# A two-layer transformer kernel: the second attention goes batch by batch, and the first batch's projection, norm and routing are issued between the second batch's units

### Which function is being tuned?

```python
# second attention: 16 heads x 2 maps, head size 8 (differential attention), not causal
p1 = softmax(einsum('bthd,bshd->bhts', q1, k1) * scaling)
p2 = softmax(einsum('bthd,bshd->bhts', q2, k2) * scaling)
attn = p1 @ v - lambda_full * (p2 @ v)                        # per head
attn = attn * rsqrt(mean(attn * attn, -1) + eps) * subln_weight * (1 - LAMBDA_INIT)
x = x + attn.reshape(B, T, 256) @ Wo.T
# second feed-forward: layer norm of x, then
scores = softmax(xn @ gate_w.T); top_w, top_i = top_k(scores, 6)     # 32 experts, 256 slots each
y = sum over the chosen experts of top_w * (silu(xn @ w1) * (xn @ w3)) @ w2
out = x + y + (silu(xn @ sw1) * (xn @ sw3)) @ sw2                    # shared expert
```

### What was edited?

1. Units go batch by batch: units 0 to 7 are batch 0, units 8 to 15 batch 1 (projections, stores and loads of the split parts follow that order). The loops are written out.
2. Once batch 0's units are done, its root mean square, output projection, residual, norm, logits, choice of experts and positions are issued piece by piece between the parts of units 9 to 15, by `post_first(u, j)` on TensorE, VectorE and ScalarE (u the unit, j its quarter). They all go through one PSUM bank, `SIDE = 5`. The row scores go round two banks (3 and 4) instead of three, and run 28 blocks ahead of the scores instead of 32.
3. The squares for the head norm are taken per unit, by GpSimd, and summed per unit by VectorE (`head_sums`); only the last two units are squared by VectorE at the end.
4. After the last unit only batch 1's chain is left (`post1`). `place(1, 0)`, which gives batch 0's tokens their slots and lets the scatters begin, stands on VectorE behind the last unit's squares and its inverse root mean square.
5. The scatter's source rows and the routing's work tiles move to the room of the last four experts' first weights, which are loaded anew at the start of the expert loop (both layers). The shared expert's weights are loaded once the last unit's V is staged, instead of after the projections, and its first two products are issued ahead of `shared(1)`.

Layout, weights and the transfers:

```diff
-        SRC = take(stack_mem, T * ROW).rearrange("p (t r) -> p t r", t=T)
...
+        ROUTE = (NE - NB) * C * 2 * INTER
+        at[0] = ROUTE
+        SRC = take(W13, T * ROW).rearrange("p (t r) -> p t r", t=T)
...
-        RING = [(start + x) % 3 for start in (0, 1, 2, 1) for x in range(16)]
-        LAST = [next(k for k in range(1, 8) if RING[y - k] == RING[y]) for y in range(64)]
+        AHEAD = 28
+        UNITS = 16
...
+                sp.dma_start(W13[:, ROUTE:], d["w13"][:, ROUTE:]).then_inc(S["w13_tail"], 16)
...
+            for h in range(2):
+                store_half(1, 1, h)
             max_rows(1, 1)
             for b in range(B):
-                parts_stored(1, b, 1)
+                for h in range(2):
+                    if b + h:
+                        parts_stored(1, b, h)
...
+                sp.wait_ge(S["u1_scores"], 16 * u + 16)
+                load_unit(u + 4)
+                max_rows(u + 2, (u + 2) % 4)
             max_rows(14, 2)
             max_rows(15, 3)
-            for b in range(B):
-                sp.wait_ge(S[f"wo_psum{b}"], 4)
+            sp.wait_ge(S["u1_va"], UNITS)
```

TensorE:

```diff
             def post1():
-                ln_transposes(5, 0)
-                route_logits(1, 0)
-                turn_logits(1, 0)
-                positions(1, 0)
-                ln_transposes(5, 1)
+                for i in range(2):
+                    transpose_pair(6, 1, i, S["att_ready1"], i + 1, 4 + i)
+                for i in range(2):
+                    out_pair(1, 1, i)
+                first_half(1, 1)
+                for i in range(2):
+                    ln_pair(5, 1, i, 4 + i)
                 route_logits(1, 1)
...
-                def row_scores(w, slot, i4, x, start=False):
-                    i, m = x // MU, x % MU
+                def row_scores(z):
+                    w, x = z // 16, z % 16
+                    slot = w % 4
                     if x == 0:
-                        pe.wait_ge(stk[slot], STACK * ((4 if slot >= 2 else 0) + i4 + 1))
-                    y = 16 * slot + x
-                    if not (start and y < LAST[y]):
-                        pe.wait_ge(S["u1_maxed"], 16 * w + x - LAST[y] + 1)
-                    mm(PS[:, 3 + RING[y], :], QS[slot][0:96, m, i * P:(i + 1) * P], KS[slot][0:96, m, :],
+                        pe.wait_ge(stk[slot], STACK * ((4 if slot >= 2 else 0) + w // 4 + 1))
+                    if z >= 2:
+                        pe.wait_ge(S["u1_maxed"], z - 1)
+                    mm(PS[:, 3 + z % 2, :], QS[slot][0:96, x % MU, x // MU * P:(x // MU + 1) * P], KS[slot][0:96, x % MU, :],
                        start=True, stop=True).then_inc(S["u1_max"], 1)
...
+                def post_first(u, j):
+                    if (u, j) == (11, 0):
+                        transpose_pair(6, 0, 0, S["att_ready0"], 1, SIDE)
+                    elif (u, j) == (11, 2):
+                        xt_wait(6, 0, 0)
+                        transpose_pair(6, 0, 1, S["att_ready0"], 2, SIDE)
+                    elif (u, j) == (12, 1):
+                        xt_wait(6, 0, 1)
+                        out_pair(1, 0, 0, SIDE)
+                    elif (u, j) == (12, 3):
+                        pe.wait_ge(S["res_done0"], 3)
+                        out_pair(1, 0, 1, SIDE)
+                    elif (u, j) == (14, 1):
+                        ln_pair(5, 0, 0, SIDE)
+                    elif (u, j) == (14, 2):
+                        xt_wait(LN_TURN[5], 0, 0)
+                        ln_pair(5, 0, 1, SIDE)
+                    elif (u, j) == (14, 3):
+                        route_logits(1, 0)
+                    elif (u, j) == (15, 0):
+                        turn_logits(1, 0)
+                    elif (u, j) == (15, 3):
...
+                            y = 16 * u + 4 * j + m
+                            if y >= 3:
+                                pe.wait_ge(S["u1_exp"], y - 2)
+                            mm(PS[:, y % 3, :], KS[u % 4][0:99, m, j * P:(j + 1) * P], QS[u % 4][0:99, m, :],
                                start=True, stop=True).then_inc(S["u1_scores"], 1)
-                            if not (last and u4 > 1):
-                                row_scores(u + 2, (u4 + 2) % 4, i4 + (u4 + 2) // 4, 4 * j + m)
+                            if y + AHEAD < 16 * UNITS:
+                                row_scores(y + AHEAD)
...
+                for z in range(AHEAD):
+                    row_scores(z)
+                    if 8 <= z < 16 and z % 2:
+                        project_v((z - 9) // 2)
+                    if z == 19:
+                        turn_maxima(0)
+                    if z >= 20 and z % 2 == 0:
+                        project_v(4 + (z - 20) // 2)
+                pe.wait_ge(S["a1_v"], T)
...
-                    out_pair(1, 1, i)
+                for u in range(UNITS):
+                    unit(u)
+                av(UNITS - 1, 3)
+                pe.wait_ge(S["u1_rows"], UNITS - 1)
```

VectorE:

```diff
             def post1():
-                residual(1, 0)
-                moments(5, 0)
-                norm(5, 0)
                 residual(1, 1)
                 moments(5, 1)
-                shift(1, 0)
-                choose(1, 0)
...
+                def head_rows(b, g):
+                    return XN[:, TB * b:TB * b + TB, g * 32:(g + 1) * 32]
+                def head_sums(b, g):
+                    for k in range(2):
+                        last = v.tensor_reduce(rms[:, k, :].rearrange("p (t h) -> p t h", t=T)[:, TB * b:TB * b + TB, 2 * g:2 * g + 2],
+                                               HSQ[k].rearrange("p t (h e) -> p t h e", e=HD), AX_X, ALU.add)
+                    return last
+                def squares(b, g):
+                    x, (a, z) = head_rows(b, g), HSQ
                     ch.link(v.tensor_scalar(a, x, 4e18, -4e18, ALU.min, ALU.max))
                     v.tensor_tensor(a, a, a, ALU.mult)
-                    ch.link(v.tensor_scalar(b_, x, 2.0 ** -40, 1e18, ALU.mult, ALU.min))
-                    ch.link(v.tensor_scalar(b_, b_, -1e18, None, ALU.max))
-                    ch.link(v.tensor_tensor(b_, b_, b_, ALU.mult))
-                    for k, sq in enumerate((a, b_)):
-                        last = v.tensor_reduce(rms[:, k, :].rearrange("p (t h) -> p t h", t=T)[:, t0:t1, h0:h1],
...
+                def post_first(u, j):
+                    if (u, j) == (9, 3):
+                        inverse_rms(0)
+                    elif (u, j) == (10, 3):
+                        scale_rows(0)
+                    elif (u, j) == (12, 2):
+                        add_pair(1, 0, 0, SIDE)
+                    elif (u, j) == (13, 0):
+                        add_pair(1, 0, 1, SIDE)
+                    elif (u, j) == (13, 1):
+                        all_stats(1, 0)
+                    elif (u, j) == (13, 2):
+                        moments(5, 0)
+                    elif (u, j) == (14, 0):
+                        norm(5, 0)
+                    elif (u, j) == (15, 0):
+                        shift(1, 0)
+                    elif (u, j) == (15, 1):
+                        choose(1, 0)
...
+                def unit(u):
                     for j in range(TB):
...
+                        for k in range(4):
+                            z = 16 * u + 4 * j + k + AHEAD
+                            if z < 16 * UNITS:
+                                maximum(z)
+                        if j == 2 and u >= 2:
+                            dve.wait_ge(S["u1_sq"], u - 1)
+                            head_sums((u - 2) // 8, (u - 2) % 8).then_inc(S["u1_sum"], 1)
+                        if j == 3 and u:
+                            rows(u - 1)
+                        post_first(u, j)
...
+                dve.wait_ge(S["u1_diff"], UNITS - 1)
+                dve.wait_ge(S["u1_sum"], UNITS - 2)
+                squares(1, 6)
+                rows(UNITS - 1)
+                dve.wait_ge(S["u1_diff"], UNITS)
+                squares(1, 7)
                 inverse_rms(1)
+                place(1, 0)
                 scale_rows(1)
```

ScalarE and GpSimd:

```diff
+                def post_first(u, j):
+                    if (u, j) == (10, 1):
+                        rms_root(0)
+                    elif (u, j) == (11, 1):
+                        evacuate_pair(6, 0, 0, SIDE, subw[:, 0:1])
+                    elif (u, j) == (11, 3):
+                        evacuate_pair(6, 0, 1, SIDE, subw[:, 0:1])
+                    elif (u, j) == (13, 3):
+                        deviation(5, 0)
+                    elif (u, j) == (14, 1):
+                        evacuate_pair(LN_TURN[5], 0, 0, SIDE)
+                    elif (u, j) == (14, 2):
+                        evacuate_pair(LN_TURN[5], 0, 1, SIDE)
+                    elif (u, j) == (14, 3):
+                        copy_logits(1, 0)
+                    elif (u, j) == (15, 0):
+                        exp(1, 0)
+                    elif (u, j) == (15, 1):
+                        copy_rows(0)
...
+                def squares(u):
```

(152 more changed lines are left out.)

323 lines of the change are left out of this document (149 added, 174 removed).

### What did one profiled run look like?

The page is one execution under the profiler, slowest core; times in us unless marked ns, Lnnn a source line. Parts: engine busy times, 40 slices in busy tenths (PEclk is TensorE's granted clock), DMA queues, the critical chain, the costliest instruction groups (busy, mean ns, idle before and its releaser), DMA issues.

```text
span 992.3 us, 14593 instructions
## 1 busy us (share of the span) xinstructions
PE 804.8 (81%) x4064; PEld 476.7 (48%) x4064; DVE 508.9 (51%) x1287; ACT 445.9 (45%) x908; POOL 378.3 (38%) x426
## 2 busy tenths in 40 slices
PE   6853778767699999955699999999577649999991
PEld 4531224445467777742143333332255427777771
DVE  5895887652123333315588888886772113332331
ACT  3255875431134444463257777778441104444440
POOL 0362000067536666661500111111017726666663
PEclk9985999878999999986699999999778969999996
DMA  8927779223457777759654211110013436777766
GB/s 263 325 86 166 180 152 421 112 90 131 152 111 151 147 149 146 149 92 105 142 172 127 45 45 44 43 44 2 1 48 129 140 119 139 150 148 150 149 111 159
DMA packets 107048, 129.82 MB, mean 131 GB/s; under 512 B 19128, under 2 KB 96888, under 8 KB 106104
## 3 DMA queue, kind: packets, MB, share of 16 engines
q1 hardware_dynamic: 83960, 98.24, 35.8%
q0 software_dynamic: 23040, 31.00, 19.1%
HBM read 72.79 MB, written 56.21 MB: 130 GB/s over the span
## 4 chain that ended last, share of the span: by engine, by line
PE 48%; issue 13%; DVE 13%; DMA 11%; POOL 8%; ACT 4%; SPq 2%; POOLq 1%; DVEq 0%; ACTq 0%
PE PS L740 9%; PE PS L765 6%; PE PS L866 5%; PE PS L841 5%; PE PS L825 5%; POOL xbuf L1755 4%; DMA y1b<-stack_mem,meta_i 4%; DMA y0b<-stack_mem,meta_i 3%; DVE nm L1289 2%; PE PS L689 2%; PE PS L728 2%; PE PS L429 2%; PE PS L752 1%; PE PS L707 1%; POOL y1a L1771 1%
## 5 line engine op out<-in xcount | busy, mean ns | idle before, releaser
L740 PE MATMUL PS<-W,stack_mem 128*128 (+1 forms) x512 | 177.3, 471 | 3.3 <-DVE stack_mem L1233 3.3
L1289 DVE TENSOR_REDUCE nm<-PS 128x1 f32<-128x512 f32 x256 | 160.4, 684 | 33.1 <-PE PS L825 33.0
L1658 ACT ACTIVATE e_mem<-PS 128x512 f32<-128x512 f32 x256 | 138.3, 596 | 45.9 <-PE PS L866 45.0
L1250 DVE TENSOR_TENSOR e_mem<-e_mem,PS 128x176 f32<-128x176 f32 x128 | 43.3, 338 | 220.2 <-ACT e_mem L1600 190.6
L1755 POOL DMA_INDIRECT xbuf<-stack_mem,idx x96 | 94.4, 983 | 137.3 <-issue 83.1
L765 PE MATMUL PS<-stack_mem,e_mem 88*128 88x256 f32 x512 | 121.4, 380 | 2.1 <-ACT e_mem L1580 2.1
L740 PEld LDWEIGHTS PS<-W,stack_mem 128*128 128x128 f32 x512 | 94.5, 195 | 36.9 <-DVE stack_mem L1233 4.6
L825 PE MATMUL PS<-stack_mem 96*128 96x512 bf16 x256 | 100.2, 399 | 8.3 <-DMA stack_mem<-parts 6.9
L1590 ACT ACTIVATE stack_mem<-PS,meta_w 128x256 f32<-128x256 f32 x128 | 53.7, 470 | 117.5 <-PE PS L765 117.5
L765 PEld LDWEIGHTS PS<-stack_mem,e_mem 88*128 88x128 f32 x512 | 92.4, 190 | 13.0 <-ACT e_mem L1580 2.6
L866 PE MATMUL PS<-stack_mem 99*128 99x512 bf16 x256 | 95.9, 383 | 2.2 <-POOL VA L1792 1.0
(11 more groups left out here) (201 smaller groups left out, 1209.9 us busy)
## 6 DMA issues: line engine op xcount, KB each, us to landing
stack_mem<-xbuf SPq DMA_DIRECT2D x64, 289.0 KB, 3.8
stack_mem<-w_dram SPq DMA_DIRECT2D x64, 176.0 KB
xbuf<-empty SPq DMA_DIRECT2D x2, 4624.0 KB, 26.4
parts<-W SPq DMA_DIRECT2D x64, 128.0 KB
W<-w_dram SPq DMA_DIRECT2D x3, 2560.0 KB, 25.2
W<-w_dram SPq DMA_DIRECT2D x2, 3584.0 KB, 12.8
stack_mem<-parts SPq DMA_DIRECT2D x32, 192.0 KB
stack_mem<-parts SPq DMA_DIRECT2D x64, 96.0 KB
```

Of the source, the lines that this page charges most:

```text
L740: last = mm(PS[:, 2 + 2 * (k % 2) + s, 0:2 * INTER], XBT[k % 2][:, c, s * P:(s + 1) * P], W13[:, bass.ds(e * (C * 2 * INTER) + c * 2 * INT ...
L1289: v.tensor_reduce(nm[:, slot % 2, x // MU, x % MU:x % MU + 1], PS[:, 3 + RING[16 * slot + x], :], AX_X, ALU.max, negate=True).then_inc(S[" ...
L1658: act_fn(E[j % 2][:, m, :], PS[:, RING[16 * u4 + 4 * j + m], :], ACT.Exp, scale=SCALE1)\
```

### What were the times without the change?

| what | value |
|---|---|
| time before | 990.7 us (988.9 to 990.97) |
| the profiled execution's own time / its span | 994.07 us / 992.3 us |
| mean granted TensorE clock | 0.901 of full |
| busy: PE, DVE, ACT, POOL | 804.8 us (81%), 508.9 us (51%), 445.9 us (45%), 378.3 us (38%) |
| row maxima: DVE TENSOR_REDUCE 128x512 (L1289) | x256, 160.4 us, 684 ns each |
| exponentials: ACT ACTIVATE 128x512 (L1658) | x256, 138.3 us, 596 ns each |
| scatters: POOL DMA_INDIRECT (L1755) | x96 in both layers, 983 ns each |
| one table load of ACT (L1679, L1441) | 1.28 us each |

### What was predicted before the run?

The prediction took TensorE to bound the units, VectorE close behind, with a serial chain and scatters after them. Savings of 25 + 5 less costs of 9 and 8 gave 13 us faster, 978 us, range 965 to 992.

### Did it help?

The edit cost 2.2% of the run time.

The kernel takes 1,010.9 us after the change (median of 4 runs, 1,010.5 to 1,013.7) and 990.8 us before (median of 4 runs, 988.9 to 993.6). The ratio on record is 1.0216, 95% interval 1.0188 to 1.0244 (the two medians alone give 1.0203). It is slower by 20 us. The profiled execution has a span of 1,008.9 us against 992.3.

A forecast was written before the change was run, and what follows sets the result against it.

The forecast's parts named there:

- strongest other side: In every unit, two banks and VectorE's extra work make 12.6 us 14.5, moved work costs 12: about 1,000 us; slower overall 0.15.
- the price of the two banks: In the units, two row-score banks instead of three and VectorE's extra work cost 0.6 us per unit, 8 us over 14.
- What bounds the units: In the units, TensorE bounds at 49.5 of 50 us busy at full clock, VectorE close behind at 43.0.
- the head sums: In each unit, the new head sums add 0.5 us to VectorE, which with the unit's rows nears 11.4 of 12.6 us.
- The cost of the moved work: Batch 0's work moved into the units, on TensorE, VectorE and ScalarE (four table loads of 1.28 us), costs 9 us.
- The saving behind the last unit: After the last product with V, first scatter at 9 us instead of 35, experts near 76 instead of 101: 25 us saved.
- The saving at the start: At the start, 28 row blocks at 0.62 us each, better interleaved with V, instead of 32 taking 26 us, save about 5.
- The reload of the last experts' weights: Loading the last weights anew, together with writing out the loops, was put at nothing.

### Why was the prediction wrong?

The prediction was 13 us faster, 978 us, with a range up to 992; the kernel became 20 us slower, 1,010.9 us. Its strongest other side was that two banks tie TensorE to VectorE with 14.5 us per unit and that the moved work costs 12 us, which gives about 1,000 us. That is what happened, and somewhat more of both: 14.9 us per unit, and 16 us.

**The main cause is the loss of the third PSUM bank for the row scores.** With that alone made to the kernel before, it took 1,023.1 us, 1.0281 of its time. With the third bank given back to the changed kernel for row-score blocks 28 to 199, and nothing else, it took 991.5 us, 0.9974 of the time of the kernel before instead of 1.0216. A unit takes 14.5 to 14.9 us with two banks and 12.6 to 12.7 with three, in either kernel. The step of the prediction that failed is the price of the two banks, 0.6 us per unit and 8 us in all; it is 2.2 us per unit and about 30 in all.

- **What bounds the units.** That TensorE bounds them, with VectorE close behind, was right of the kernel before (49.5 and 43.0 us busy of 50) and misled about the kernel after. There neither is full: 45.0 and 37.6 busy of 50. A ring of buffers, filled by one engine and emptied by another in turn, is a third limit when both are nearly full; busy shares don't show it.
- **The price of the two banks was mis-sized by a factor near four.** The prediction took 0.6 us per unit, from VectorE's total work, 11.4 us of the 12.6 of a unit. Measured: 2.2 us per unit. The work was sized about right: 37.6 of 50 us busy is 11.2 us of a unit of 14.9. What the sum left out is waiting: VectorE waited 10.4 us in three units for row-score blocks, 3.5 us per unit, against 1.5 us before. And the head sums, which the prediction counted in, cost 0.1 us per unit (14.8 us without them and the squares, 14.9 with them). What counts is how long each engine is away from the ring. TensorE is away 1.06 us for each product with V; VectorE clears both banks and then idles 0.8 us, four times a unit. VectorE is away 1.0 us for the unit's rows; both banks fill and TensorE idles 1.0 us. The stretch between two products with V in which the rows begin takes 4.32 us with two banks (587.15 to 591.47) and 2.84 with three (565.42 to 568.26), 1.5 us of the 2.2. The other three stretches of a unit take 3.31, 3.57 and 3.69 us against 3.27, 3.26 and 3.29. With three banks VectorE had a queue behind its rows and made seven reductions in 4.27 us without a pause, and TensorE was busy 49.95 of 50 us.
- **How much of the 2.2 us is the product with V and how much the rows** is read from these lines only, and no run separates them. With the product with V issued in halves, each half took as long as the whole; VectorE's waits rose from 3.5 to 6.0 us per unit and the unit from 14.9 to 17.5 us. So each absence of TensorE of 1 us costs VectorE a pause of 0.8 us in this ring of two banks; what the rows cost without it stays open.
- **The cost of the moved work was put at 9 us, and measured 16.** With batch 0's pieces moved behind the last unit, at two banks, the stretch from unit 10 to the last product with V took 82.9 us instead of 99.1. The prediction counted the work; the two-bank ring hands it on. What VectorE does stops TensorE: while VectorE was away 3.0 us for a unit's rows and the scaling of batch 0's, TensorE waited 3.02 us. Up to 3.4 of the 16 us are the clock, which stood at half for 3.4 us twice behind such waits, and nowhere in the units of the kernel with the pieces late.
- **The saving behind the last unit was right, and so was its working.** Forecast: first scatter at 9 us instead of 35, scatters and shared expert both done near 71, experts at 76 instead of 101. Measured: 9.1, scatters done at 70.4 and the shared expert at 71.9, experts at 75.8.
- **The saving at the start was forecast as 5 us and came out at 6.2, in part by luck.** From the first row-score block to the first score product the kernel took 25.7 us before and 22.2 after, so the change saved 3.5. The other 2.7 us lie ahead of it, where the profiled executions of the changed kernel and its variants differ by 5.7 us among themselves (first row-score block at 480.5 to 486.2). In the 25.7 us TensorE's clock stood at half for 16.2 us, in the 22.2 us for 11.4, so part of the 3.5 is the clock and not the order of the work.
- **The reload of the last experts' weights was rightly put at nothing**: the expert loop takes 185.8 us against 186.1.
- With the measured sizes the sum closes: -6.2 at the start, +48.7 in the units, -25.5 behind them, -0.4 in the expert loop, +16.6 us in the spans. The units divide by the profiled executions with the pieces late: 197.8 us with three banks and 228.4 with two, so 30.6 us are the bank; 244.6 with the pieces inside, so 16.2 us are the pieces; the remaining 1.9 us, from 195.9 before, are all else. The interleaving itself repays little even apart from the bank: it saves 25.3 us behind the units and costs 16.2 in them, a net of 9 us by the profiled executions and of 4 by the ratios (1.0256 with the pieces late, 1.0216 with them inside). With three banks the interleaving up to block 199 took 0.9974 of the time before, and the pieces late 1.0000. So it gains a few us, against about 28 us for the bank that it needs.

The Trainium skill, "PSUM — Partial Sum Buffer", Specifications (TRN2), gives eight banks per partition. No run here shows their number, but this kernel's layout uses banks 0 to 7, three for the scores and three for the row scores, so the bank for batch 0's pieces had to come from somewhere.

### What carries over to other kernels?

Before taking a buffer out of a ring between two engines, look not at their busy shares but at the longest time that either is away from the ring, and ask whether the buffers left cover it: here one buffer of three covered absences of 1 us on either side and was worth 28 us. Work slipped into such a loop costs the stall that it causes on the other engine as well. A serial tail that is moved into a loop of nearly full engines pays much of its saving back in the loop: here 16 of 25 us, before the bank is counted.

### What did the runs show of the hardware?

Products whose outputs lie in different groups of 32 partitions run side by side. The product with V has four maps, each writing 32 partitions of one bank: all four take 1.06 us (8 instructions of about 600 ns each), and two of them alone take 1.05 us (4 instructions). TensorE's next block starts 1.00 us behind the first product in the one case (587.15 to 588.15) and 0.99 us in the other (585.76 to 586.75). Splitting such a set saves nothing and pays the time twice. This agrees with the Trainium skill, "TensorEngine Tiling (Array Packing)", When to Use Tiling, which gives fourfold column tiling for a left operand with a free dimension of 32.

VectorE's reductions of 128 x 512 from PSUM follow each other at 0.6 us (7 in 4.27 us) although one alone shows 0.69 us, so the 684 ns that a group's mean shows overstates what a run of them costs.
